# Two-layer graph attention: a step's products in a new order, and the layer-0 result turned by VectorE blocks and device memory

## The diff under test

- TensorE's order in a regular step becomes ty2, g, v, w0s, scores, ty1, w12, pv. g and v of a graph move from the end of one step to the next one, behind ty2.
- The projection xw, whose two products (512 and 258 columns) alternated, is done as two blocks: w0s (258 columns) ahead of the scores, w12 (512 columns) ahead of pv.
- The eight PSUM banks become two sets of four, X and Y, that successive products take in turn.
- For graphs 1 to 14, x1 is no longer transposed by TensorE. VectorE transposes 32x32 blocks (four instructions of 128x256), four DMAs write them to device memory, one DMA reads them back with the blocks in their places, and ScalarE and VectorE make the high and low parts from SBUF. Graphs 0 and 15 keep the TensorE transposes.
- The row si, which went through device memory from graph 2 on, does so from graph 1 on, and its two DMAs are issued by SyncE instead of ScalarE. The adjacency is loaded by tiles in four DMAs.
- VectorE, ScalarE and GpSimd follow in new orders. The low-part splits of alpha on GpSimd come at the end of the step that makes alpha rather than at the start of the next, the first of them between the two halves of the layer-0 inverse deviation.

The core of the diff (the first, second and last steps are rearranged in the same way and are left out where they show nothing new):

```diff
-    SI_FIRST = 2
+    SI_FIRST = 1
+    X1_FIRST = 1
...
-        y1 = sb("y1", [P, 2, D])
+        y1_h = sb("y1_h", [P, 2, 2, D])
+        y1, h = y1_h[:, 0, :, :], y1_h[:, 1, :, :]
...
+        x1_blocks = y1_h[:, :, :, :].rearrange("p k t d -> p (k t d)").rearrange("p (q c t r) -> p q c t r", q=4, c=C, t=T)
+        x1t_raw = shared[:, 0:1024].rearrange("p (b c t r) -> p b c t r", b=4, c=C, t=T)
+        x1_dram = nc.dram_tensor("x1_blocks_moved", (4, 32, 4, T * D // 4), f32, kind="Internal").ap()
...
-        SCORES = [ps[0], ps[2], ps[7], ps[1]]
-        TY2 = [ps[3], ps[4], ps[5], ps[7]]
-        XW12 = [ps[6], ps[1], ps[3], ps[4]]
-        XW0S = [ps[0], ps[2], ps[7], ps[5]]
-        BK0_SPREAD = ps[5]
-        SI = ps[7]
-        TY1 = [ps[6], ps[0], ps[1], ps[2]]
-        PV = [ps[3], ps[6], ps[4], ps[5]]
-        X1T = [ps[0], ps[1]]
-        G = [ps[2], ps[3]]
-        V = [ps[6], ps[4], ps[5], ps[1]]
...
+        X, Y = ps[0:T], ps[T:2 * T]
+        SCORES, TY1, PV = X, Y, Y
+        SI, M = Y[0], [Y[1], Y[2]]
+        BK0_SPREAD = X[3]
+
+        def ty2_bank(graph, t):
+            return Y[t] if graph == 0 else X[t]
+
+        def w12_bank(graph, t):
+            return Y[t] if graph == 0 else X[t]
+
+        def w0s_bank(graph, t):
+            return X[t] if graph <= 1 else Y[t]
+
+        def x1t_bank(graph, c):
+            return Y[c] if graph == 0 else X[c]
+
+        def g_bank(graph, c):
+            return X[C + c] if graph == B - 1 else Y[C + c]
+
+        def v_bank(graph, t):
+            return Y[t] if graph == B - 1 else X[t]
...
-        adj_loaded, x_loaded, xt_loaded = sem("adj_loaded", 2), sem("x_loaded", 2), sem("xt_loaded", 2)
+        adj_loaded, x_loaded, xt_loaded = sem("adj_loaded", 2 * T), sem("x_loaded", 2), sem("xt_loaded", 2)
...
+            def x1_by_dma(self, k):
+                return X1_FIRST <= self.it + k < B - 1
+
+            def x1_moves(self, k):
+                return self.it + k - X1_FIRST + 1
+
+            def turned(self, k, c):
+
+                return (T if self.it + k == B - 1 else 0) + (c + 1) * (T // C)
...
+            def spread_si(at):
+
+                wait(sp, si_blocks_ready, at.si_count(2))
+                sp.dma_start(si_dram.rearrange("o (t b r) -> (o b) t r", t=T, b=4),
+                             si_blocks[0:P:32, :, :]).then_inc(si_stored, 16)
+                wait(sp, si_stored, 16 * at.si_count(2))
+                if at.si_count(2) > 1:
+                    wait(sp, leaky_ready, at.done(1))
+                sp.dma_start(si_row[:, :], si_dram.to_broadcast([P, N])).then_inc(si_loaded, 16)
+
+            def move_x1(at):
+
+                n = at.x1_moves(1)
+                wait(sp, x1_blocks_ready, T * n)
+                wait(sp, x1t_loaded, 16 * (n - 1))
+                for b in range(4):
+                    sp.dma_start(x1_dram[:, :, b, :].rearrange("q j f -> j q f"),
+                                 x1_blocks[32 * b:32 * b + 32, :, :, :, :].rearrange("j q c t r -> j q (c t r)")
+                                 ).then_inc(x1_stored, 16)
+                wait(sp, x1_stored, 64 * n)
+                sp.dma_start(x1t_raw.rearrange("p b c t r -> p (b c t r)"),
+                             x1_dram.rearrange("q j b f -> (q j) (b f)")).then_inc(x1t_loaded, 16)
...
-                    wait(sp, p_ready, at.tile(0, T - 1))
-                    load_adj(at.slot(2), at.graph(2))
+                if at.si_by_dma(2):
+                    spread_si(at)
+                if at.live(0) and at.live(2):
+                    for t in range(T):
+                        wait(sp, p_ready, at.tile(0, t))
+                        load_adj(at.slot(2), at.graph(2), t)
                 if at.is_step(B):
                     rows = out[B - 1].rearrange("(p t) d -> p t d", t=T)
                     for half in range(2):
...
+                if at.x1_by_dma(1):
+                    move_x1(at)
...
+            def ty2(at, tiles):
+                def operands(j):
+                    wait(pe, y2_lo_ready, at.tile(1, j))
+                    wait(pe, alpha_lo_ready, at.tile(1, j))
+
+                for t in tiles:
+                    if at.is_step(-1) and t == 0:
+                        wait(pe, leaky_ready, at.done(1))
+                    elif at.is_step(-1) and t == 1:
+                        pe.wait_ge(m_copied, 3)
+                    aggregate(ty2_bank(at.graph(1), t), alpha_hi[:, at.slot(1), :, :], alpha_lo[:, at.slot(1), :, :],
+                              y2_hi, y2_lo, t, arrive=operands if t == 0 else None).then_inc(ty2_done, 1)
+
+            def x1_transposes(at, k):
+
+                graph = at.graph(k)
+                wait(pe, h_ready, at.done(k))
+                for c in range(C):
+                    if graph == B - 1:
+                        wait(pe, p_exp_ready, at.tile(k - 1, c))
+                    for t in range(T):
+                        if c == 0:
+                            wait(pe, x1_ready, at.tile(k, t))
+                        last = pe.transpose(x1t_bank(graph, c)[:, nodes(t)], x1[:, t, nodes(c)], ident[:, :])
+                    last.then_inc(x1t_done, T // C)
+
+            def g_product(at):
+
+                graph = at.graph(0)
+                if graph == 0:
+                    pe.wait_ge(w1_split, 1)
+                elif graph == B - 1:
+                    wait(pe, p_exp_ready, at.done(-1))
+                else:
+                    wait(pe, r2_ready, at.done(-1))
+                for cc in range(C):
+                    wait(pe, x1t_hi_ready, at.chunk(0, cc))
+                    for c in range(C):
+                        to = g_bank(graph, c)
+                        pe.matmul(to[:, :], m_hi[:, cc, nodes(c)], x1t_hi[:, cc, :], start=(cc == 0), stop=False)
+                        pe.matmul(to[:, :], m_lo[:, cc, nodes(c)], x1t_hi[:, cc, :], start=False, stop=False)
+                    wait(pe, x1t_lo_ready, at.chunk(0, cc))
+                    for c in range(C):
+                        last = pe.matmul(g_bank(graph, c)[:, :], m_hi[:, cc, nodes(c)], x1t_lo[:, cc, :],
+                                         start=False, stop=(cc == C - 1))
+                        if cc == C - 1:
+                            last.then_inc(g_done, T // C)
+
+            def v_product(at):
+                for t in range(T):
+                    if at.is_step(B - 1):
+                        wait(pe, r2_ready, at.tile(-1, t))
+                    else:
+                        wait(pe, y1_ready, at.tile(1, t))
+                    product(v_bank(at.graph(0), t), [
+                        (s[:, c, nodes(t)], m[:, c, :])
+                        for c in range(C) for s, m in ((x1t_hi, wv_hi), (x1t_hi, wv_lo), (x1t_lo, wv_hi))
+                    ]).then_inc(v_done, 1)
+
+            def node_terms(x_hi, x_lo, t, columns):
+                return [(s[:, c, nodes(t)], w[:, c, columns]) for c in range(C)
+                        for s, w in ((x_hi, w_hi), (x_hi, w_lo), (x_lo, w_hi))]
+
+            w12_columns, w0s_columns = slice(0, 2 * D), slice(2 * D, 2 * D + E)
+
+            def w0s_product(at):
+                wait(pe, xt_lo_ready, at.done(2))
+                for t in range(T):
+                    if at.is_step(-2):
+                        if t == 0:
+                            pe.wait_ge(w0_split, 1)
+                            pe.wait_ge(wa_split, 1)
+                        elif t == T - 1:
+                            pe.wait_ge(bias_step, 1)
+                    elif t == 2:
+                        wait(pe, g_lo_ready, at.done(0))
+                    product(w0s_bank(at.graph(2), t), node_terms(xt_hi, xt_lo, t, w0s_columns)).then_inc(w0s_done, 1)
+
+            def w12_product(at, tiles=range(T)):
+                x_hi, x_lo = (x1t_hi, x1t_lo) if at.is_step(-1) else (xt_hi, xt_lo)
+                for t in tiles:
+                    if at.is_step(-1):
+                        wait(pe, u0_ready, at.tile(2, t))
+                    else:
+                        wait(pe, p_exp_ready, at.tile(0, t))
+                    product(w12_bank(at.graph(2), t), node_terms(x_hi, x_lo, t, w12_columns)).then_inc(w12_done, 1)
...
-                    if t == 2 and at.live(1) and not at.si_by_dma(1):
-                        wait(pe, leaky_ready, at.done(1))
-                    elif t == T - 1:
-                        wait(pe, v_lo_ready, at.done(0))
+                    if not at.is_step(B - 1):
+                        wait(pe, v_lo_ready, at.tile(0, t))
...
-                    to12, to0s = xw_banks(at, t)
-                    passes = [(s[:, c, nodes(t)], w, c) for c in range(C)
-                              for s, w in ((x_hi, w_hi), (x_hi, w_lo), (x_lo, w_hi))]
-                    for n, (x_part, w_part, c) in enumerate(passes):
-                        if at.is_step(-2) and t == 0 and n == 0:
-                            pe.wait_ge(w0_split, 1)
-                            pe.wait_ge(wa_split, 1)
```

(300 more changed lines are left out.)

893 lines of the change are left out of this document (339 added, 554 removed).

## The program it belongs to

```python
# layer 0, per graph (X 512x256, A 512x512)
Xw = X @ Wv + bv
sj, si = Xw @ aw[:d, 0], Xw @ aw[d:, 0]
e = leaky_relu(sj[None, :] + si[:, None] + ab[0], 0.2)
alpha = A * exp(e)
transition = alpha / (alpha.sum(-1, keepdims=True) + 1e-12)
H, Xk = 0, X
for k in range(3):
    H = H + Xk @ Wk[k] + bk[k]
    Xk = transition @ Xk
x = layernorm(x + relu(H))
# layer 1
q, k, v = x @ Wq.T + bq, x @ Wk.T + bk, x @ Wv.T + bv
w = adj * exp(q @ k.T)
w = w / w.sum(axis=2, keepdims=True)
x = layernorm(x + w @ v)
```

## The kernel as it stood

| | us |
|---|---|
| time, median of 3 runs (lowest to highest) | 629.51 (628.81 to 629.85) |
| the profiled execution's own time | 629.82 |
| its span | 627.8 |
| PE busy | 615.2 (98%) |
| PEld busy | 569.3 (91%) |
| DVE busy | 537.8 (86%) |
| ACT busy | 332.4 (53%) |
| POOL busy | 330.3 (53%) |
| DMA queues, share of 16 engines | 23% |

### Profiler output for the unedited kernel

How to read it: one execution, slowest core, us unless ns; L and a number is a source line. 1 busy time by engine, 2 the same in 40 slices (tenths; PEclk the granted TensorE clock), 3 DMA queues, 4 the chain that set the end, 5 groups by cost and what they waited for, 6 DMA issues and landing times.

```text
span 627.8 us, 12160 instructions
## 1 busy us (share of the span) xinstructions
PE 615.2 (98%) x4200; PEld 569.3 (91%) x4200; DVE 537.8 (86%) x1389; ACT 332.4 (53%) x680; POOL 330.3 (53%) x424
## 2 busy tenths in 40 slices
PE   8999999999999999999999999999999999999995
PEld 7898899999999999989999999999999999999984
DVE  5689798997978889797997979889798997979986
ACT  4555454645536455464655546455464655536434
POOL 0747356473754647455473654647455473624642
PEclk9999999999999999999999999999999999999999
DMA  8511201313022132202313022131211312020001
GB/s 288 215 35 51 90 12 68 118 68 118 10 94 84 68 118 68 90 29 69 117 68 118 1 88 99 68 118 67 81 40 68 119 68 84 2 88 32 33 3 67
DMA packets 14796, 49.05 MB, mean 78 GB/s; under 512 B 2059, under 2 KB 4110, under 8 KB 12686
## 3 DMA queue, kind: packets, MB, share of 16 engines
q1 hardware_dynamic: 11744, 43.79, 19.8%
q10 hardware_dynamic: 2990, 4.49, 2.6%
HBM read 39.85 MB, written 8.42 MB: 77 GB/s over the span
## 4 chain that ended last, share of the span: by engine, by line
PE 86%; DVE 7%; ACT 3%; issue 1%; DMA 1%; POOL 0%; POOLq 0%; ACTq 0%; DVEq 0%
PE bank L360 39%; PE bank L413 12%; PE bank L415 7%; PE bank L328 6%; PE bank L345 4%; PE bank L349 4%; PE bank L344 4%; PE bank L485 2%; PE bank L489 2%; PE bank L486 2%; PE bank L473 2%; DVE p_lo L804 1%; DVE shared L863 1%; DVE alpha L936 1%; PE bank L544 1%
## 5 line engine op out<-in xcount | busy, mean ns | idle before, releaser
L360 PE MATMUL bank<-y_hi,alpha_hi 128*128 128x256 f32 (+1 forms) x512 | 145.1, 283 | 0.9 <-DVE y_lo L804 0.5
L360 PE MATMUL bank<-y_hi,alpha_lo 128*128 128x256 f32 (+1 forms) x512 | 144.7, 283 | 0.0
L360 PE MATMUL bank<-y_lo,alpha_hi 128*128 128x256 f32 x512 | 144.3, 282 | 0.0
L1191 POOL TENSOR_TENSOR alpha_lo<-alpha,alpha_hi 128x512 fp32r<-128x512 f32 x60 | 79.8, 1330 | 87.2 <-ACT alpha_hi L713 84.6
L360 PEld LDWEIGHTS bank<-y_hi,alpha_hi 128*128 128x128 f32 x512 | 97.4, 190 | 3.1 <-DVE y_lo L804 1.0
L360 PEld LDWEIGHTS bank<-y_hi,alpha_lo 128*128 128x128 f32 x512 | 97.2, 190 | 0.6
L360 PEld LDWEIGHTS bank<-y_lo,alpha_hi 128*128 128x128 f32 x512 | 97.4, 190 | 0.0
L360 PE MATMUL bank<-v_hi,p_hi 128*128 128x258 f32 x256 | 73.8, 288 | 0.1
L360 PE MATMUL bank<-v_hi,p_lo 128*128 128x258 f32 x256 | 72.3, 282 | 0.0
L360 PE MATMUL bank<-v_lo,p_hi 128*128 128x256 f32 x256 | 72.0, 281 | 0.0
L936 DVE TENSOR_TENSOR alpha<-alpha,adj_sb 128x512 f32<-128x512 f32 x64 | 59.1, 924 | 3.7 <-ACT alpha L707 3.7
(11 more groups left out here) (148 smaller groups left out, 1860.2 us busy)
## 6 DMA issues: line engine op xcount, KB each, us to landing
adj_sb<-in_adj_t_dram SPq DMA_DIRECT2D x16, 1024.0 KB, 4.8
x_sb<-in_x_dram SPq DMA_DIRECT2D x16, 512.0 KB, 4.1
out_dram<-shared SPq DMA_DIRECT2D x15, 512.0 KB, 3.7
xt<-in_x_t_dram SPq DMA_DIRECT2D x14, 512.0 KB, 5.4
si_row<-si_line ACTq DMA_DIRECT2D x14, 256.0 KB, 3.5
xt<-in_x_t_dram SPq DMA_DIRECT2D x4, 256.0 KB, 5.6
shared<-in_w_all_dram ACTq DMA_DIRECT2D x2, 256.0 KB, 4.2
out_dram<-shared SPq DMA_DIRECT2D x2, 256.0 KB, 2.3
```

The costliest lines, as they stand in the source:

```text
L360: last = pe.matmul(dst[:, 0:y.shape[-1]], a[:, j, nodes(t)], y[:, j, :], start=(j == 0 and n == 0), stop=(j == T - 1 and n == 2))
L1191: pool.tensor_tensor(alpha_lo[:, at.slot(1), t, :], alpha[:, t, :], plain(alpha_hi[:, at.slot(1), t, :]), ALU.subtract).then_inc(alpha_lo_ ...
```

## Measured

Run time went up by 4.9%.

| | before | after |
|---|---|---|
| time, median (lowest to highest), us | 629.42 (628.81 to 629.85) | 661.04 (656.09 to 662.82) |
| ratio to before, 95% interval | 1 | 1.0491 (1.0433 to 1.0548) |
| span of the profiled execution, us | 627.8 | 658.9 |
| PE busy | 615.2 (98%) | 620.0 (94%) |
| DVE busy | 537.8 (86%) | 536.7 (81%) |

The change is slower by 31.6 us. Its four runs lie 6.7 us apart, and their time falls with the clock that TensorE was granted: the fastest, 656.09 us, had a mean of 0.979, the slowest, 662.82 us, one of 0.969. The step is the time from one si block transpose on VectorE to the next, averaged over 13 intervals: (560.75 - 70.30) / 13 before, (580.33 - 59.93) / 13 after. It grew by 2.30 us; 14 steps make 32 us, so all of the loss is in the regular steps.

What follows compares the result with a forecast made beforehand. The prediction took TensorE to bound the regular steps. From 629.5 us it subtracted 15.1 for the removed transposes and added 4 for VectorE's new order, giving about 618 us, range 609 to 645.

Steps and rivals of the forecast that it cites:

- TensorE bounds the steps, and is never idle in them: Regular steps: TensorE never idle in about 39 us, so a product taken off it shortens the step if VectorE follows.
- The transposes are 1.08 us a step, 15.1 us: TensorE, 14 graphs: removing eight transposes each, 112 at 0.134 us, saves 15.1 us, 1.08 us a step.
- The block turns are 0.4 us each, and the trip through device memory, put at 7 us, is hidden: VectorE: four block transposes add 1.6 us a step; two DMA legs, about 7 us, hide behind w12, pv and ty2.
- VectorE is then busy 36 us of 37.9, 95%: VectorE, regular step: with the block transposes added, busy about 36 us of a hoped-for 37.9 us.
- VectorE's new order costs 0.3 us a step, 4 us in all: VectorE behind ty1: layer 0, block transposes, alpha multiplies and y2 splits before next ty2; allowance 0.3 us a step, 4 us.
- The way to the other side: Regular steps: VectorE's chain, waiting for GpSimd and the last alpha tile, sets 40.2 us a step, about 646 us; slower 0.38.

## Looking back

### Why the prediction was wrong

It said 618 us, 609 to 645; the kernel takes 661.04 us where the one before takes 629.42.

**The main cause** is the order on GpSimd. The new order places the first alpha split (the one that forms the low part of alpha's first tile), 1.30 us and itself waiting for alpha, between the two halves of the layer-0 inverse deviation. VectorE waits 1.79 us a step for the second half, everything behind it is late (norm, block turns, alpha multiplies, the later alpha splits), and TensorE, whose ty2 now stands first in the step, stands still for alpha. With the two halves together and the splits behind them, all else as changed, the kernel took 631.01 us: 30.0 of the 31.6 us. About 17 of the 30 us are waiting: 1.22 us a step, from 38.97 to 37.75 us at 2.4 GHz, in 14 steps.

That kernel is still no faster than the one before. TensorE waits 0.82 us a step for the last low part of alpha, behind GpSimd's own splits and roundings, and that is as much as the removed transposes save (0.79 us): 37.75 us a step against 37.73.

**The second part of the loss is the clock.** After the two gaps at the head of the step TensorE ran at 1.2 GHz for a while in nine steps. With those gaps filled by matmuls whose result is thrown away the kernel took 647.66 us, 13.4 us less. These 13.4 us are part of the 30.0, since they go with the gaps. The Trainium skill, "TensorE: Matmul & The Clock Gate", Part 1, says that "the default state is throttled, and activity releases the throttle"; the trace agrees: behind the gaps the granted clock is 0.50 and the matmuls start 0.215 us apart, where they started 0.12 us apart before, and with TensorE busy from 324 on it is at 1.00 again from 327.

A step adds up: 37.73 us before, minus 0.79 for the transposes, plus 2.05 of waiting, is 38.99 us, and the kernel with the gaps filled by matmuls shows 38.97. The clock adds 13.4 / 14 = 1.0 us, which makes 39.9 against 40.03 measured.

Point by point:

- *TensorE bounds the steps, and is never idle in them.* True before. But the step was put at about 39 us, which was the length of the stretch of trace that had been read; it takes 37.73 us. So the stretch's busy times were taken for a step's, on a base that was 1.3 us too long.
- *The transposes are 1.08 us a step, 15.1 us.* Too much. That divided busy time by their number, and the busy time of a group contains the end of its last instruction, which overlaps the next group. The eight go by in 0.79 us, in the trace before from the start of the first (343.65) to the start of the matmul behind them (344.44):

```profile
343.65 1.04 PE L473 MATMUL bank<-ident,x 128*128 128x128 f32 x8
344.44 0.37 PE L360 MATMUL bank<-v_hi,p_hi 128*128 128x258 f32 x1
```

  That is 11 us for 14 graphs, not 15. The Trainium skill, "Trainium Kernel Development and Optimization", Performance Expectations, calls matmul busy time a bad metric for the distance to roofline "because matmuls are pipelined"; this case agrees for the price of one group too: 1.04 us busy, 0.79 us of time.
- *The block turns are 0.4 us each, and the trip through device memory, put at 7 us, is hidden.* Right. Two turns take 0.76 us, the legs 2.2 and 3.4 us, and in no kernel did TensorE wait for the trip.
- *VectorE is then busy 36 us of 37.9, 95%.* Wrong. It is busy 33.1 us a step, against 33.0 before, although the turns add 1.5 us. Part of that is made up by the alpha multiplies, four a step, which take 0.24 us less each (924 to 686 ns). VectorE was not full, and the loss came from its waits.
- *VectorE's new order costs 0.3 us a step, 4 us in all.* **This is the step that failed.** The pieces were named, the split of 1.33 us ahead of the second half and the waits that were there already, and then a size was guessed instead of the chain being laid out in time. It costs 2.05 us of TensorE's time a step, and 1.0 us more by the clock, which the sum did not have at all: 28.7 + 13.4 = 42.1 us in place of 4. With 11 us for the transposes, 629.4 - 11 + 42.1 is 660.5 us, and 661.04 was measured.
- *The way to the other side* was the right mechanism: a chain through VectorE and GpSimd, not TensorE, sets the step. It was given 0.38. It put the step at 40.2 us, and 40.03 was measured, but that is luck: 40.2 was 1.2 us on top of a base of 39 us, and the step grew by 2.30 us from 37.73. The two errors cancel in the step and not in the time, which it put at 646 us.
- *The block turn itself* is not what made the kernel slower. Undone alone it left 650.01 us; undone together with the order on GpSimd it was 3.0 us worse than kept. But its saving is not all had either: with GpSimd mended and ty2 done by halves the kernel took 628.13 us, 0.3% under before, and a step 37.57 us where TensorE's products alone would need 37.73 - 0.79 = 36.94. TensorE then waits 0.58 us for x1, whose rounding comes behind the first y1, and that behind VectorE's layer-1 work. VectorE is not full there either: 7 us earlier it waits 1.38 us for ScalarE, which has the rounding of one alpha tile, itself waiting for VectorE, ahead of the exponential that VectorE needs. Whether this wait or VectorE's turns (1.5 us a step) hold back the rest of the saving was not tried.

### What to carry to other kernels

When work moves off the engine that is full, lay out the chain of the engines that now must follow, with in-order programs and start times, from one use to the next; a share of 95% says nothing of a wait in the middle. A short operation that others wait for (an inverse deviation, 0.9 us) must not stand behind a long one that itself waits (an alpha split), and the operands of the product that stands first in a step have no time to be late. Price a removed group by the time from its first start to the next group's start, and where a new wait opens on TensorE, add what the clock takes afterwards.

### What the runs showed of the hardware

- Two gaps of 0.56 and 1.49 us beyond the usual pace, 0.4 us apart, were followed at once by 3.4 us at 1.2 GHz in nine of the regular steps and not in the others, which had gaps of about the same length. One gap a step, of 1.34 us idle at the same place (transposes back on TensorE) or of 1.36 us before g (ty2 by halves of sources), was followed by it in no step. The only slow stretch in the regular steps of these two kernels came behind two gaps again, of 1.78 and 0.26 us.
- VectorE's low part of y1 (128x256, two inputs and the output in SBUF) took 415 ns at the least, 740 in the middle and 1518 at the most after the change, and 604 on average before against 830 after, while its alpha multiply (128x512) went from 924 to 686. The slow ones are those that run beside a long operation of GpSimd. The y1 low part took 421 ns on average with GpSimd idle, before and after, and 1127 ns in the 27 cases beside GpSimd's low-part split of xt, after. The alpha multiply took 684 ns with GpSimd idle and 1142 ns in the 29 cases that lie partly beside an alpha split, before; after, 45 of the 64 have GpSimd idle. The new order changed which instruction of VectorE meets which of GpSimd.

```profile
L835 DVE TENSOR_TENSOR y_lo<-y_h,y_hi x64: 415/740/1518, 28.6 to 613.7; 128x256 fp32r<-128x256 f32 x64
```
